# Third attention: keys held as padded rows, 64-row score products and 32-row weighing products

**Trace summary.** How to read it: one execution, slowest core, us unless ns; L and a number is a source line. 1 busy time by engine, 2 the same in 40 slices (tenths; PEclk the granted TensorE clock), 3 DMA queues, 4 the chain that set the end, 5 groups by cost and what they waited for, 6 DMA issues and landing times. The chain is left out here.

```text
span 788.1 us, 17365 instructions
## 1 busy us (share of the span) xinstructions
PE 462.9 (59%) x7436; PEld 370.6 (47%) x7436; DVE 480.5 (61%) x1034; ACT 291.4 (37%) x692; POOL 229.8 (29%) x186
## 2 busy tenths in 40 slices
PE   4774766575432327566737677435778776513970
PEld 2663624444332304453637567424667665512750
DVE  4778887238999686411667776575455665441544
ACT  5434456404111317642444342324446444101430
POOL 4264608013631033200032421020112233263460
PEclk8897866685555658877867886587989999555995
DMA  9011000000000060000000000004200000011215
GB/s 311 29 28 27 2 0 2 5 2 1 0 1 1 2 145 27 2 4 2 2 0 2 1 1 3 2 1 139 76 2 2 8 9 15 14 44 48 58 41 168
DMA packets 24068, 24.21 MB, mean 31 GB/s; under 512 B 3920, under 2 KB 20112, under 8 KB 23672
## 3 DMA queue, kind: packets, MB, share of 16 engines
q1 hardware_dynamic: 22200, 19.72, 8.7%
q0 software_dynamic: 1792, 3.38, 1.3%
HBM read 14.78 MB, written 8.32 MB: 29 GB/s over the span
## 5 line engine op out<-in xcount | busy, mean ns | idle before, releaser
L709 PE MATMUL PS<-XT,W 128*128 128x128 f32 x512 | 74.9, 304 | 15.5 <-ACT AR L1015 14.2
L709 PEld LDWEIGHTS PS<-XT,W 128*128 128x128 f32 x512 | 68.6, 212 | 22.0 <-ACT AR L1015 17.7
L1015 ACT ACTIVATE AR<-PS,W 128x128 f32<-128x128 f32 x256 | 69.0, 371 | 16.3 <-PE PS L709 16.1
L430 POOL TENSOR_TENSOR AR<-AR,SM 128x544 f32<-128x544 f32 x16 | 17.5, 1096 | 194.7 <-DVE SM L1363 194.7
L437 POOL TENSOR_TENSOR AR<-AR,Cn 128x1024 f32<-128x1024 f32 x16 | 30.8, 1923 | 77.6 <-DVE AR L1379 77.6
L729 PE MATMUL PS<-AR 64*64 64x64 f32 x1024 | 37.3, 249 | 26.6 <-DVE SM L1383 15.2
L657 PE MATMUL PS<-AR 32*32 32x32 f32 x2048 | 26.8, 218 | 38.9 <-issue 27.2
L729 PEld LDWEIGHTS PS<-AR 64*64 64x64 f32 x1024 | 35.1, 160 | 30.7 <-issue 18.5
L657 PEld LDWEIGHTS PS<-AR 32*32 32x32 f32 x2048 | 25.0, 131 | 42.8 <-issue 33.7
L1125 ACT ACTIVATE AR<-PS,W 128x308 f32<-128x308 f32 x32 | 16.6, 517 | 62.4 <-PE PS L849 62.4
L753 PE MATMUL PS<-AR,W 128*128 128x128 f32 x256 | 39.0, 315 | 0.0
(11 more groups left out here) (250 smaller groups left out, 1238.6 us busy)
## 6 DMA issues: line engine op xcount, KB each, us to landing
AR<-fc SPq DMA_DIRECT2D x2, 2048.0 KB, 11.4
W<-w SPq DMA_DIRECT2D x1, 3702.5 KB, 13.8
yscr<-AR SPq DMA_DIRECT2D x8, 256.0 KB, 5.7
AR<-yscr SPq DMA_DIRECT2D x8, 256.0 KB, 4.9
xscr<-AR SPq DMA_DIRECT2D x1, 1225.5 KB, 9.1
Cn<-cst SPq DMA_DIRECT2D x1, 1067.0 KB, 8.2
AR<-xscr SPq DMA_DIRECT2D x16, 64.5 KB
XT<-xT SPq DMA_DIRECT2D x4, 256.0 KB, 8.7
```

The costliest lines, as they stand in the source:

```text
L430: pool.tensor_tensor(Sc, Sc, mx3.rearrange("p (h o) -> p h o", o=1).broadcast_to([P, H3, K3]), ALU.subtract).then_inc(c_s3, 1)
L709: ins = mm(PS[:, c // 4, (c % 4) * P:(c % 4 + 1) * P], wt(name, c * P, (c + 1) * P), x, start=True, stop=True)
L1015: ins = A(dst[:, c, :], PS[:, c // 4, (c % 4) * P:(c % 4 + 1) * P], ACT.Identity, bias=wt(bias, c, c + 1))
```

**Old kernel.**

| what | value |
|---|---|
| time, median of 3 runs | 789.36 us (788.92 to 791.11) |
| the profiled execution | 789.9 us, span 788.1 us |
| TensorE matmuls (PE) | 462.9 us busy, 59%, 7436 records |
| VectorE (DVE) | 480.5 us, 61% |
| ScalarE (ACT) | 291.4 us, 37% |
| GpSimd (POOL) | 229.8 us, 29% |
| mean granted TensorE clock | 0.748 |

**Reference program.**

```python
q = (x @ WQ_w + WQ_b).reshape(Bx, Lx, nh, d)             # Bx=64, Lx=32, nh=16, d=64
k = (x @ WK_w + WK_b).reshape(Bx, Lx, nh, d)
ak = (ax @ WK_w + WK_b).reshape(Bx, 1, nh, d)
av = (ax @ WV_w + WV_b).reshape(Bx, 1, nh, d)
pad_k = jnp.pad(k, ((0, 0), (1, 1), (0, 0), (0, 0)))
k_shift = jnp.stack([pad_k[:, t:Lx + t] for t in range(3)], axis=3)
K = jnp.concatenate([akb, k_shift], axis=3)              # akb, avb: ak, av for every position
V = jnp.concatenate([avb, k_shift], axis=3)
scores = jnp.einsum('blhd,blhjd->blhj', q, K) / jnp.sqrt(jnp.float32(d))
alphas = jax.nn.softmax(scores, axis=-1)
att = jnp.einsum('blhj,blhjd->blhd', alphas, V).reshape(Bx, Lx, nh * d)
return att @ WO_w + WO_b
```

**Modification.** The keys are written by ScalarE straight into `kp3`, with 34 columns for each sequence: the condition key, 32 keys, and a zero. The scores are taken from it head by head, as 64 products over 64 rows with 34 columns in place of 32 products over 128 rows with 68, and VectorE only copies the condition keys. The two PSUM banks of the scores now hold the even and the odd heads. The keys are turned by 32 products with the identity (128x32 by 128 columns) in place of 8 transposes of 128x128. The weighing is 64 products over 32 rows with 32 columns, in two batches of two sequences with a wait on the first batch between them, in place of 32 products over 64 rows with 64 columns. The masked copies on GpSimd (`diag3`, `PTd`) are gone.

```diff
--- before.py
+++ after.py
@@ -175,14 +175,12 @@
 
 
         qs = ar(0, 1024).rearrange("p (c n) -> p c n", c=C3)
-        kpl = ar(1024, 1024).rearrange("p (c n) -> p c n", c=C3)
-        kx3 = ar(2048, 2176).rearrange("p (c j h k) -> p c j h k", c=C3, j=J, h=2)
+        kp3 = ar(1024, C3 * J * K3).rearrange("p (c j k) -> p c j k", c=C3, j=J)
         kt3 = ar(4224, 1024)
         Sc = ar(5248, 544).rearrange("p (h k) -> p h k", h=H3)
         P3 = ar(5792, 544).rearrange("p (h k) -> p h k", h=H3)
         Pn3 = ar(6336, 512)
         PTc = ar(6848, 512)
-        PTd = ar(7360, 1024).rearrange("p (h i q) -> p h i q", h=H3, i=2)
         aT3 = ar(8384, 1024).rearrange("p (c n) -> p c n", c=C3)
         Pie3 = ar(9408, 64).rearrange("p (j h) -> p j h", j=J)
         PiT3 = AR[0:64, 9472:9600]
@@ -233,9 +231,9 @@
         (b_pad, b_cv, b_qm, b_qa, b_silu, b_sq, b_vt, b_st, b_bn, b_coef, b_dm, b_lm, b_vb, b_x, b_tm, b_mu, b_dev, b_dd, b_ddsq,
          b_dsq, b_std, b_stds, b_ee, b_exp, b_mixp, b_mix, b_osq, b_ors, b_on) = (sem(f"b_{n}") for n in (
              "pad cv qm qa silu sq vt st bn coef dm lm vb x tm mu dev dd ddsq dsq std stds ee exp mixp mix osq ors on").split())
-        (c_q, c_qs, c_k, c_ks, c_kx, c_t, c_ts, c_s, c_s1, c_mx, c_s3, c_p, c_pn, c_ptc, c_pie, c_ptd, c_pit, c_pits, c_pv, c_at,
+        (c_q, c_qs, c_k, c_ks, c_kx, c_t, c_ts, c_s, c_s1, c_mx, c_s3, c_p, c_pn, c_ptc, c_pie, c_pit, c_pits, c_pj, c_at,
          c_y, c_ys, c_yt, c_ytm, c_lg, c_zero) = (sem(f"c_{n}") for n in (
-             "q qs k ks kx t ts s s1 mx s3 p pn ptc pie ptd pit pits pv at y ys yt ytm lg zero").split())
+             "q qs k ks kx t ts s s1 mx s3 p pn ptc pie pit pits pj at y ys yt ytm lg zero").split())
         (d_ex, d_exps, d_oh, d_cum, d_slot, d_sc, d_xt, d_xts, d_f1, d_f1s, d_f2, d_ye, d_yt, d_yts, d_x1t, d_x1s, d_out, d_fin,
          d_xz, d_fw, d_zt, d_yz, d_di) = (sem(f"d_{n}") for n in (
              "ex exps oh cum slot sc xt xts f1 f1s f2 ye yt yts x1t x1s out fin xz fw zt yz di").split())
@@ -420,7 +418,7 @@
             def zero3():
                 pool.wait_ge(a_h, T)
                 pool.wait_ge(a_s, T)
-                pool.memset(kx3, 0.0).then_inc(c_zero, 1)
+                pool.memset(kp3, 0.0).then_inc(c_zero, 1)
                 pool.memset(EZ[:, :, 0:D], 0.0).then_inc(d_zt, 1)
                 pool.tensor_copy(EZ[:, :, D], cs("empty")).then_inc(d_zt, 1)
                 pool.tensor_copy(Y[:, :, D], cs("tok")).then_inc(c_zero, 1)
@@ -429,17 +427,7 @@
                 pool.wait_ge(c_mx, t + 1)
                 pool.tensor_tensor(Sc, Sc, mx3.rearrange("p (h o) -> p h o", o=1).broadcast_to([P, H3, K3]), ALU.subtract).then_inc(c_s3, 1)
 
-            def diag3(t):
-
-                pool.wait_ge(c_ptc, t + 1)
-                if t >= 1:
-                    pool.wait_ge(c_pv, t)
-                pool.tensor_tensor(PTd, PTc.rearrange("p (h o q) -> p h o q", h=H3, o=1).broadcast_to([P, H3, 2, L]),
-                                   cs("jm2").rearrange("p (o i u) -> p o i u", o=1, u=1).broadcast_to([P, H3, 2, L]), ALU.mult).then_inc(c_ptd, 1)
-
             def tile3(t, pieces=()):
-                if t >= 1:
-                    diag3(t - 1)
                 if t < T:
                     shift3(t)
                 for piece in pieces:
@@ -717,23 +705,28 @@
                 pe.transpose(PS[0:64, 4, 0:P], Pie3.rearrange("p j h -> p (j h)"), ident).then_inc(c_pit, 1)
 
             def weigh3(t):
-                pe.wait_ge(c_ptd, t + 1)
+                pe.wait_ge(c_ptc, t + 1)
                 pe.wait_ge(c_ts, 2 * t + 2)
                 pe.wait_ge(c_pits, t + 1)
                 if t >= 1:
                     pe.wait_ge(c_ytm, t)
                     pe.wait_ge(c_lg, t)
-                for f in range(2):
+                for i in range(2):
+                    if i:
+                        pe.wait_ge(c_pj, 2 * t + 1)
                     for h in range(H3):
-                        o = 64 * (h % 2)
-                        ins = mm(PS[o:o + 64, 4 + f, (h // 2) * 64:(h // 2 + 1) * 64], kt3[64 * f:64 * f + 64, 64 * h:64 * h + 64],
-                                 PTd[64 * f:64 * f + 64, h].rearrange("p i q -> p (i q)"), start=True, stop=True)
-                ins.then_inc(c_pv, 1)
+                        for f in range(2):
+                            j = 2 * i + f
+                            r = slice(32 * j, 32 * j + 32)
+                            o, at = 64 * (h % 2), i * 256 + (h // 2) * L
+                            ins = mm(PS[o:o + 64, 4 + f, at:at + L], kt3[r, 64 * h:64 * h + 64], PTc[r, h * L:(h + 1) * L], start=True, stop=True)
+                    ins.then_inc(c_pj, 1)
 
             def keys3(t):
                 pe.wait_ge(c_ks, 2 * t + 2)
                 for c in range(C3):
-                    ins = pe.transpose(PS[:, c // 4, (c % 4) * P:(c % 4 + 1) * P], kpl[:, c, :], ident)
+                    for j in range(J):
+                        ins = mm(PS[32 * j:32 * j + 32, c // 4, (c % 4) * P:(c % 4 + 1) * P], kp3[:, c, j, 1:L + 1], ident, start=True, stop=True)
                 ins.then_inc(c_t, 1)
 
             def scores3(t):
@@ -742,8 +735,9 @@
                     pe.wait_ge(c_s1, 2 * t)
                 for c in range(C3):
                     for j in range(J):
-                        ins = mm(PS[32 * j:32 * j + 32, 2 + c // 4, (c % 4) * 68:(c % 4 + 1) * 68], qs[:, c, 32 * j:32 * j + 32],
-                                 kx3[:, c, j].rearrange("p h k -> p (h k)"), start=True, stop=True)
+                        for i in range(2):
+                            r = slice(64 * i, 64 * i + 64)
+                            ins = mm(PS[32 * j:32 * j + 32, 2 + i, c * K3:(c + 1) * K3], qs[r, c, 32 * j:32 * j + 32], kp3[r, c, j, :], start=True, stop=True)
                 ins.then_inc(c_s, 1)
 
             def output3(t):
@@ -1012,7 +1006,7 @@
                 for c in range(C3):
                     if c % 4 == 0:
                         act.wait_ge(ready, 2 * t + 1 + c // 4)
-                    ins = A(dst[:, c, :], PS[:, c // 4, (c % 4) * P:(c % 4 + 1) * P], ACT.Identity, bias=wt(bias, c, c + 1))
+                    ins = A(dst[:, c], PS[:, c // 4, (c % 4) * P:(c % 4 + 1) * P].rearrange("p (j n) -> p j n", j=J), ACT.Identity, bias=wt(bias, c, c + 1))
                     if c % 4 == 3:
                         ins.then_inc(done, 1)
 
@@ -1032,9 +1026,10 @@
                     A(kt3[:, 512 * i:512 * i + 512], bank(i), ACT.Copy).then_inc(c_ts, 1)
 
             def weighed3(t):
-                act.wait_ge(c_pv, t + 1)
+                act.wait_ge(c_pj, 2 * t + 2)
+                a4 = aT3.rearrange("p c (i f q) -> p f i c q", i=2, f=2)
                 for f in range(2):
-                    A(aT3[:, :, 64 * f:64 * f + 64], bank(4 + f).rearrange("p (c n) -> p c n", c=C3), ACT.Copy).then_inc(c_at, 1)
+                    A(a4[:, f], bank(4 + f).rearrange("p (i c q) -> p i c q", i=2, c=C3), ACT.Copy).then_inc(c_at, 1)
 
             def out3(t):
                 act.wait_ge(c_y, t + 1)
@@ -1048,13 +1043,13 @@
                 if t < T:
                     if t == 0:
                         act.wait_ge(c_zero, 1)
-                    project3s(t, qs, "bq3", c_q, c_qs)
+                    project3s(t, qs.rearrange("p c (j n) -> p c j n", j=J), "bq3", c_q, c_qs)
                 if t >= 1:
                     image3s(t - 1)
                 if t < T:
                     if t >= 1:
-                        act.wait_ge(c_kx, t)
-                    project3s(t, kpl, "bk3", c_k, c_ks)
+                        act.wait_ge(c_s, t)
+                    project3s(t, kp3[:, :, :, 1:L + 1], "bk3", c_k, c_ks)
                 if t >= 1:
                     weighed3(t - 1)
                 if t < T:
@@ -1341,23 +1336,18 @@
 
 
             def keys3(t):
-                dve.wait_ge(c_ks, 2 * t + 2)
                 if t == 0:
                     dve.wait_ge(c_zero, 1)
                 else:
                     dve.wait_ge(c_s, t)
-                for f in range(2):
-                    o = slice(64 * f, 64 * f + 64)
-                    dve.tensor_copy(kx3[o, :, :, f, 0], ak3[o, :].rearrange("p (c b) -> p c b", c=C3)[:, :, J * t:J * t + J])
-                    ins = dve.tensor_copy(kx3[o, :, :, f, 1:L + 1], kpl[o].rearrange("p c (j n) -> p c j n", j=J))
-                ins.then_inc(c_kx, 1)
+                dve.tensor_copy(kp3[:, :, :, 0], ak3[:, :].rearrange("p (c b) -> p c b", c=C3)[:, :, J * t:J * t + J]).then_inc(c_kx, 1)
 
             def mask3(t):
                 dve.wait_ge(c_s, t + 1)
                 if t >= 1:
                     dve.wait_ge(c_p, t)
                 for i in range(2):
-                    dve.scalar_tensor_tensor(out=Sc[:, 8 * i:8 * i + 8, :], in0=PS[:, 2 + i, 0:272].rearrange("p (h k) -> p h k", h=8), scalar=1.0 / 8.0,
```

(3 more changed lines are left out.)

**Estimate beforehand.** TensorE was taken to set the pace in the eight tiles beside the routing: 789.4 us, -14 for spared waits, +7 for added TensorE work, about 782.5, shaded to 784 us for waits on ScalarE; range 776 to 794.

**Effect.** Run time went up by 2.2%.

| kernel | time (median) | ratio to before, 95% interval |
|---|---|---|
| before | 791.11 us (788.92 to 794.53, 5 runs) | 1 |
| changed | 807.61 us (806.97 to 812.93, 5 runs) | 1.0223 [1.0195, 1.0250] |

The change makes the kernel 2.2% slower, outside the forecast range. The profiled execution is the longest of the five (812.93 us, span 811.0 us).

What follows compares the result with a forecast made beforehand.

Steps and rivals of the forecast that it cites:

- The waits that go away: Late tiles: TensorE's 9.4 us wait for VectorE's key spread and about half of 9.3 us for GpSimd's copies return, -14 us.
- The premise that TensorE is nearly always busy there: Tiles beside the routing, about 540 to 680 us: TensorE is nearly always busy and sets the pace.
- The turning: Late tiles: key transposes of 1.09 us become full products with four times the instructions, 2.0 us, +0.9 us a tile.
- The weighing: Late tiles: four array squares used instead of two, 1.91 us to about 1.5 us, wait between batches included, -0.4 us.
- The scores: Late tiles: 128 smaller records in place of 64, 1.16 us to 1.5 us, +0.35 us a tile.
- The early tiles: Path of weighing, turning and scores goes from 3.32, 1.97, 1.62 us to about 2.0, 3.2, 1.6 us: nothing gained.
- The last tile: Its path loses GpSimd's copy and part of the weighing, and the tail keeps that gain; no size given.
- The other side: Small products bound by issue: 2.5 us per 128 records, about 2.8 us more per late tile, near 800 us; slower: 0.25.

**Why the prediction was wrong.**

**The main cause.** TensorE ran out of code. The change cut products into smaller ones and raised the instructions of a tile between the start of the weighing and the output from 272 to 640. In the late tiles, the eighth to the fifteenth, which run beside the routing of the experts, they ran faster than their code arrived: packets of 256 instructions came 3.5 to 4 us apart in such a burst, and never less than 3.27 us apart in any trace, while TensorE uses up 256 instructions of weighing in 2.34 us. PE then stood still in the middle of a group, 14.6 us in all from 540 to 700 us, with gaps 128 products (256 instructions) apart. The number that shows it: with the identity products made four times as wide, the same columns with 96 instructions fewer a tile, the kernel took 791.9 us in place of 807.6, and all gaps but two (5.4 us) of the late tiles went; with as many instructions and a quarter of the columns it took 820.4 us, and the gaps grew to 26.5 us. The Trainium skill ("Runtime: NRT & Kernel Launch", section Instruction fetch mechanics) says that code is refilled in 16 KiB blocks of 256 instructions; the trace agrees, with 81 packets of 16 KB for 20760 PE instructions. The same section says that the fetch is hidden since instructions are dispatched more slowly than they arrive. That isn't so in these tiles: 2.34 us for 256 instructions is 9 ns each, and a packet every 3.6 us is 14 ns each. The measurement decides.

**The waits that go away: right in size, by another reason.** The prediction gave 14 us for the spared waits on VectorE's key spread and GpSimd's copies, 18.7 us in the trace of before. It held some back since the turning would wait for ScalarE's writing out of the keys. Both waits are absent from the changed kernel's trace, and no turning of a late tile waits for ScalarE. In their place stand 4.7 us ahead of the weighing for ScalarE's copy of the image weights, so 14 us are left; that the sum agrees is in part luck. The premise that TensorE is nearly always busy there was too strong: it was busy in 75 of the 100 us from 570 to 670 us. With the padded-row scores alone, where the wait for GpSimd stays and that for VectorE falls from 9.4 to 4.0 us in the late tiles, the kernel took 779.0 us against 791.5 us for the kernel of before, run beside it. Not all of these 12.5 us come from the late tiles: in the traces the eighth tile's image product (the small product ahead of the weighing, a mark for where a tile begins) starts 2.9 us earlier (542.8 for 545.7 us), where nothing was forecast, and the eight tiles from there on take 114.6 us for 122.0.

**The turning: right in its streaming time, wrong in what else it brings.** Estimated 2.0 us a tile at the better clock, measured 1.95 us in tiles at that clock without a gap, against 1.09 us for transposes. With the new weighing, transposes gave 784.6 us, 8 full products 791.9 us and 32 products of a quarter 807.6 us. So full products in place of transposes cost 7.3 us, and cutting them in four 15.7 us more. In the traces the eight late tiles took 140.1 us with the cut products and 122.9 us with the wide ones. Of these 17.2 us, 9.2 are gaps for want of code (14.6 against 5.4 us); the rest isn't assigned, but went with a granted clock of 0.91 for 0.96 from 570 to 670 us, and two of the cut turnings took 3.5 to 3.6 us without their gaps (the granted clock was 0.57 from 590 to 594 us). The 7.3 us don't show in the late tiles, which took 126.2 us with transposes, gaps included; they were gained ahead of them, where the eighth tile's image product started at 538.1 us for 545.1. The prediction knew of the fourfold number of instructions and priced only the columns; for the supply of the code it had no term. This is the step that failed.

**The weighing: wrong in sign.** Estimated 1.5 us, on the ground that four squares of the array work at a time; measured 2.34 us, where the old one took 1.91 us, and 3.94 us for 3.32 us in an early tile at the lower clock. The wait between the two batches isn't what costs; the chain of waits shows them 0.04 us apart:

```profile
...
603.78 1.17 PE PS L722 x64
604.95 0.04 issue
604.99 1.13 PE PS L722 x64
...
```

64 small products take 2.34 us, 37 ns each, and 32 large ones 1.91 us, 60 ns each: half the rows and half the columns don't give half the time. The 37 ns hold in tiles without a gap, so they aren't a want of code. Over eight late tiles the estimate was off by 0.84 x 8, or 6.7 us.

**The scores: about right.** Estimated 1.5 us, measured 1.29 us where code was at hand.

**The early tiles: wrong in the path, off by little in the sum.** The path of weighing, turning and scores was to stay at 6.8 us. It took 3.94 + 3.64 + 1.55 = 9.1 us in the tile at 451 us, and 2.34 + 1.96 + 1.56 = 5.9 us in the one at 433 us, which ran at the better clock. The eighth tile's image product starts only 3.6 us later than before (549.3 for 545.7 us), as TensorE's wait for VectorE ahead of the weighings fell from 15.2 to 8.8 us.

**The last tile: hardly a gain.** It was to keep what the spared copy and a shorter weighing give. From its image product to its output products it took 6.9 us for 7.1: the wait is gone, but the weighing takes 4.84 us, a gap of 0.6 us included, for 3.32.

**The other side.** The strongest contrary case was that the small products are bound by their issue, with 2.5 us for each group of 128 records and 800 us for the kernel. It had the right quantity, the number of instructions, but the wrong place: a group of 128 records runs in 1.3 to 2.3 us at the better clock when its code is there, and the loss comes from the supply over several groups. That its 800 us came nearer to the measured 807.6 us than the forecast did is luck. The trace of before had the same sign: 1.4 us of waits for nobody at the scores, and more at the 32x32 products of the delta-rule block, 14.6 us from 340 to 500 us.

Added up in the two traces, from the eighth tile's image product to the sixteenth's: 122.0 us before, 140.1 us after. The eight stretches from weighing to output make 20.7 us of that (45.6 to 66.3). In them the waits for VectorE (9.4 us) went and gaps came (14.6 for 1.4 us), and the products at the better clock cost 11.4 us more ((0.43 + 0.86 + 0.13) x 8); 5.5 us of the stretches aren't assigned, turnings at the lower clock among them. Ahead of the weighing 3.5 us were saved (9.8 to 6.3), and the rest of the tiles took 1.0 us more. The profiled execution was itself 5 us above the median.

**What to carry to other kernels.**

Count TensorE's instructions beside its columns. When several groups of small products follow one another, work out from the code queue's packets how fast code arrives (here 256 instructions in 3.3 us at best and 3.5 to 4 us in a burst, where each fp32 product is two product and two load instructions), and compare it with the run of the group; waits without a releaser that lie a fixed number of records apart are the mark of it. A change that spares another engine's work by cutting products is best taken in parts: here the padded scores alone were worth 1.6%, while the turning that came with them lost 23 us of 807.6 (784.6 us with transposes).

**What the runs showed of the hardware.**

TensorE's code has a rate of its own: over seven kernels the 16 KB packets that carry it never started less than 3.27 us apart.

Taking work away from TensorE can slow it down: with three quarters of the turning's columns left out, and as many instructions, the granted clock from 570 to 670 us was 0.74 for 0.91, and the kernel was 12.8 us slower. What lowered the clock stays open.

GpSimd's masked copy also held up VectorE. In the kernel before, a VectorE product of two operands (first fence) that began while GpSimd's copy ran (second fence) took 1.98 us, and the like one just after it 0.41 us. The same trace has a two-operand operation of 30 elements at 1.93 us under a masked copy and at 0.19 us without one, while a reciprocal under it took its usual 0.20 us.

```profile
...
448.25 1.98 DVE L1262 TENSOR_TENSOR AR<-AR 128x240 f32<-128x240 f32 x1
...
450.71 0.41 DVE L1262 TENSOR_TENSOR AR<-AR 128x238 f32<-128x238 f32 x1
...
```

```profile
...
448.01 1.97 POOL L437 TENSOR_TENSOR AR<-AR,Cn 128x1024 f32<-128x1024 f32 x1 [0.99 <-DVE AR L1379]
```

With the masked copies and the key spread gone, VectorE's busy time fell from 480.5 to 437.7 us, which is more than the 28 us of key copies that were taken away (32 x (0.68 + 0.19) us). With the key spread gone and the masked copies kept it is 457.4 us. No run shows what these 20 us are worth in the kernel's time; the late tiles of the changed kernel wait for VectorE at their scores no more.
